# Gathered rows scaled two tiles ahead, gathers paced by transposed tiles, and six routing parts in a routed feed-forward

## What was changed

In the layers after the first, tile i+2 is scaled in step i instead of tile i (tiles 0 and 1 are scaled ahead of the loop as before). Gather t (t from 4) is issued only once tile t-4 of its layer has been transposed. In the last layer the gather of the residual rows of tile t waits until t pieces have been added. The sorted tiles are routed in six parts, with tile 15 alone in the last, and the steps behind the loop follow suit. Some of the matmuls that only keep TensorE busy are fewer or moved.

```diff
-    PARTS = [(0, 4), (4, 8), (8, 11), (11, 14), (14, 16)]
+    PARTS = [(0, 4), (4, 8), (8, 11), (11, 13), (13, 15), (15, 16)]
...
-                    elif t == 4:
-                        pool.wait_ge(s["source_ready"], 2 * layer + 2)
+                    elif t >= 4:
+                        if t == 4:
+                            pool.wait_ge(s["source_ready"], 2 * layer + 2)
+                        pool.wait_ge(s["xT_mm"], layer * NT + t - 3)
                     g.indirect_dma_start(
                         out=xin[:, t, :], out_offset=None, in_=region,
...
                 for t in range(NT):
+                    pool.wait_ge(s["y_ready"], (L - 1) * PIECES + t)
                     g.indirect_dma_start(
                         out=yrows[0][:, t, 0:D], out_offset=None, in_=x2_rows,
...
                     evac_yT(layer, NT - 1)
-                    exponentials(layer + 1, 3)
                     exponentials(layer + 1, 4)
+                    exponentials(layer + 1, 5)
...
             for q in range(4):
-                stay_warm(banks[7], 8)
+                stay_warm(banks[7], 2)
                 ranks(0, q)
...
                     ranks(r, 3)
-                    stay_warm(banks[7], 6)
+                    stay_warm(banks[7], 3)
                     ranks(r, 4)
+                    stay_warm(banks[7], 4)
+                    ranks(r, 5)
                     stay_warm(banks[7], 34)
...
                 def step(i):
-                    if layer > 0 and 2 <= i < NT:
-                        scale(layer, i)
+                    if layer > 0 and i + 2 < NT:
+                        scale(layer, i + 2)
...
                 if routes:
-                    choose(r, 3)
-                    weigh(r, 3)
                     largest(r, 4)
                     put(r, 3)
                     choose(r, 4)
                     weigh(r, 4)
+                    largest(r, 5)
                     put(r, 4)
+                    choose(r, 5)
+                    weigh(r, 5)
+                    put(r, 5)
```

## The computation

```python
def _unipool_layer(xt, router, W1, W2):      # xt 2048x128, W1 16x128x512, W2 16x512x128
    probs = jax.nn.softmax(xt @ router, axis=-1)
    w, idx = jnp.max(probs, axis=-1), jnp.argmax(probs, axis=-1)
    def body(acc, params):
        w1, w2, i = params
        h = jax.nn.silu(xt @ w1) @ w2
        return (acc + jnp.where(idx == i, w, 0.0)[:, None] * h, None)
    out, _ = jax.lax.scan(body, jnp.zeros_like(xt), (W1, W2, jnp.arange(16)))
    return out
# _L0_ffn_ref: xt = layernorm(x); for router in routers: xt = _unipool_layer(xt, router, W1, W2)
# x = x + xt
```

## The kernel as it stood

| what | before |
|---|---|
| median of 3 runs | 706.57 us |
| profiled execution, its own time | 701.39 us |
| its span | 699.6 us |
| PE busy | 525.8 us (75%) |
| DVE busy | 335.9 us (48%) |
| ACT busy | 298.5 us (43%) |
| POOL busy | 213.8 us (31%) |
| mean granted clock of PE | 0.894 |

### Its profile

One profiled execution on the slowest core, in us unless ns is written; L12 is line 12 of the kernel. 1 busy time (PEld: TensorE's weight loads), 2 busy tenths in 40 slices (PEclk: granted clock), 3 DMA queues, 4 the chain that ended last, 5 costly groups with the idle time before them and its releaser, 6 DMA issues.

```text
span 699.6 us, 16660 instructions
## 1 busy us (share of the span) xinstructions
PE 525.8 (75%) x5941; PEld 438.4 (63%) x5941; DVE 335.9 (48%) x928; ACT 298.5 (43%) x785; POOL 213.8 (31%) x267
## 2 busy tenths in 40 slices
PE   2799999987795479997557799755789885437893
PEld 2477777765462379983456798344679744436893
DVE  3577778775854035564323456522335552113473
ACT  1467677776330156551224455122445412113561
POOL 7323222202026720034720003472000447630053
PEclk9999999999987679999659999967999986658997
DMA  4866666340201200001100000110000101110010
GB/s 119 260 216 202 202 201 203 142 173 2 61 13 50 50 13 2 1 26 40 46 15 1 1 2 25 40 51 13 1 1 2 33 31 51 46 27 1 1 39 24
DMA packets 30079, 42.51 MB, mean 61 GB/s; under 512 B 5552, under 2 KB 23344, under 8 KB 27952
## 3 DMA queue, kind: packets, MB, share of 16 engines
q10 hardware_dynamic: 2304, 17.30, 7.1%
q1 hardware_dynamic: 22576, 13.38, 6.4%
q0 software_dynamic: 5120, 10.76, 5.3%
HBM read 17.70 MB, written 23.72 MB: 59 GB/s over the span
## 4 chain that ended last, share of the span: by engine, by line
PE 52%; issue 16%; DVE 11%; ACT 7%; another core or an unknown queue 6%; POOL 3%; DMA 2%; DVEq 1%; ACTq 0%; POOLq 0%
PE bank L872 15%; PE bank L889 13%; PE bank L691 5%; PE bank L672 4%; ACT pp L579 3%; PE bank L650 2%; PE bank L861 2%; DVE pp L1221 2%; DVE xin L1166 2%; DVE ppT L1005 2%; POOL expert_rows L360 1%; PE bank L644 1%; PE bank L809 1%; PE bank L840 1%
## 5 line engine op out<-in xcount | busy, mean ns | idle before, releaser
L1221 DVE SCALAR_TENSOR_TENSOR pp<-pp,bank 128x512 f32<-128x512 f32 x124 | 85.3, 688 | 217.7 <-ACT pp L579 177.2
L889 PE MATMUL bank<-w,pp 128*128 x992 | 148.9, 297 | 14.9 <-issue 10.5
L872 PE MATMUL bank<-vm,ppT 128*128 x992 | 153.1, 304 | 0.4 <-ACT vm L570 0.4
L889 PEld LDWEIGHTS bank<-w,pp 128*128 128x128 f32 x992 | 132.0, 207 | 20.0 <-issue 17.9
L360 POOL DMA_INDIRECT expert_rows<-yrows,place_i x64 | 62.5, 976 | 261.8 <-DVE place_i L1151 244.8
L872 PEld LDWEIGHTS bank<-vm,ppT 128*128 128x128 f32 x992 | 136.8, 214 | 2.6 <-issue 0.7
L579 ACT ACTIVATE pp<-bank 128x512 f32<-128x512 f32 x124 | 74.2, 598 | 143.1 <-PE bank L872 82.7
L567 ACT COPY ppT<-w 128x512 f32 x124 | 76.7, 619 | 46.7 <-DVE piece_tile L1184 30.5
L861 PE MATMUL bank<-ident,xin 128*128 128x128 f32 x64 | 23.6, 369 | 96.1 <-DVE xin L1166 73.6
L861 PEld LDWEIGHTS bank<-ident,xin 128*128 128x128 f32 x64 | 10.0, 157 | 108.9 <-DVE xin L1166 83.6
L372 POOL DMA_INDIRECT xin<-expert_rows,source_i x64 | 61.1, 955 | 28.1 <-issue 17.7
(11 more groups left out here) (180 smaller groups left out, 635.1 us busy)
## 6 DMA issues: line engine op xcount, KB each, us to landing
expert_rows<-yrows ACTq DMA_DIRECT2D x16, 1056.0 KB, 5.3
w<-in_L_ffn_W_dram SPq DMA_DIRECT2D x32, 256.0 KB, 5.6
cx<-in_ctx_dram SPq DMA_DIRECT2D x16, 128.0 KB, 5.1
x_rows<-xs SPq DMA_DIRECT2D x1, 1024.0 KB, 5.0
expert_rows<-yrows,place_i POOLq DMA_INDIRECT x64
xin<-expert_rows,source_i POOLq DMA_INDIRECT x64
xs<-in_x_dram SPq DMA_DIRECT2D x1, 768.0 KB, 5.9
xs<-in_x_dram SPq DMA_DIRECT2D x1, 256.0 KB, 3.0
```

The source lines that it names most:

```text
L872: last = mm(banks[2 + j % 2][:, c * P:(c + 1) * P], w1_piece[:, j % 2, c * P:(c + 1) * P], xT[:, ds(tile_of[j] * P, P)], start=True, stop= ...
L889: last = mm(banks[6 + j % 2][:, 0:D], hh[:, j % 2, c * P:(c + 1) * P], w2[:, ds(e * FF + c * P, P)], start=(c == 0), stop=(c == FC - 1))
L1221: v.scalar_tensor_tensor(hh[:, j % 2, :], th[:, j % 2, :], 1.0, banks[2 + j % 2][:, :], ALU.add, ALU.mult).then_inc(s["h_ready"], 1)
```

## Timing with the edit

Faster: a run takes 13.3% less time than it did.

The changed kernel takes 610.62 us (median of 4 runs, 606.87 to 617.03), against 704.44 us before (4 runs, 699.62 to 711.03): ratio 0.867, 95% interval 0.8583 to 0.8757. The time lies inside the stated range; the saving is 94 us where 80 were forecast. Ratios leave out runs that lie over 1.5% above the fastest of their kernel.

The account below looks back on a forecast made before the run. In each layer's sorted pass PE is fed one 128-row tile per step, and the wait that ends last decides the step. Savings of 36 + 36 + 8 = 80 us from 706.6 gave 627 us, range 600 to 660.

Parts of the forecast that it names:

- The steady step: Steps 7 to 16 of layers 1 to 3: 3.22 to 1.90 us, 11.9 us a layer, 36 us in three.
- The gain at the heads: Steps 2 to 7, layer 1: 28.85 to 17 us; 12 us a layer, 36 in three, plus 8 in layer 0.
- the fetch reading: Layer heads: ScalarE's 6.96 us wait in layer 1 read as instruction fetch queued behind back-to-back gathers; such waits sum to 49.5 us.
- the step of the prediction that paced gathers stop when an engine stalls: Layer heads: paced gathers run at most four ahead, so a stalled engine stops them and is released sooner.
- The six parts: Routing: last scatter shorter by one of 0.96 us, but an added round of small operations; counted 0, within 3 us a layer.
- The 80 us: Whole kernel: forecast saving, 36 us steady steps plus 36 us heads of three layers plus 8 us layer 0.
- The strongest way to the other side: Sorted pass: gathers land over 6 us after release, steps stay 3.2 us, head stalls spread out: 706 us; same given 0.03.

## Review

### Why the prediction was right in direction and range, and where its steps missed

**The cause.** The kernel went from 704.4 to 610.6 us by two gains in the layers. Scaling each gathered tile two tiles ahead took the serial chain "output of the previous piece, scaling, transpose" off TensorE: the step fell from 3.22 to 1.90 us, and tiles 0 to 15 of layers 1 and 2 by 17.7 us each (48.7 us with pacing alone, 30.9 and 31.0 with both). Pacing the gathers by transposed tiles took out the stall that a stream of sixteen back-to-back gathers brings to the head of every layer, with most of the low clock behind it: 9.5 to 12 us a layer in layers 1 and 2 (59.8 and 58.2 us fell to 48.7 with pacing alone; 30.9 and 31.0 went back to 42.8 and 42.5 us when it was taken out of the changed kernel). Whole kernels say the same: 657.2 us with pacing alone, 645.1 us with everything but pacing, 610.6 with all. They also show an overlap: pacing is worth 47.6 us alone (from 704.8, the kernel before measured beside it, to 657.2) and 34.5 us beside the rest (645.1 to 610.6). Most of it is in the last layer, told below.

**The steady step** of layers 1 to 3 was forecast to fall from 3.22 to 1.90 us, and is 1.90. I counted nine such steps, 11.9 us a layer; between tiles 7 and 15 there are eight, and the traces show 25.8 us before and 15.2 after: 10.6 us a layer.

**The gain at the heads** was undersized. The five steps from 2 to 7 of layer 1 took 28.85 us before. I forecast 17 us, fearing that a good part of the stall and of the low clock would stay; they take 12.2. That is 16.7 us gained in layer 1 (15.0 in layer 2) and not 12, and layer 0 gained 10.9 and not 8. The low clock goes with the idling: the granted clock was 0.50 over 30 us of the head of layer 1, and is 0.62 over 9 us and then 1.00 (with pacing alone 0.68 over 15 us and then 1.00).

**What the gathers hold up** was named wrongly. I took the wait for an instruction fetch of ScalarE that queues behind them. That it hangs on the stream is shown: with four more gathers in a layer the kernel before took 731.6 us, ScalarE's wait in layer 1 grew from 6.96 to 10.49 us, and in layer 0 ScalarE copied the first tile 20 us after its transpose. But the fetch reading doesn't hold. By the kernel's code each of the waits in question is one for a signal of TensorE, and two engines with programs of their own see it late at one time. In the changed kernel's timeline of layer 0 the first tile is transposed at 236.69; ScalarE, which copies it, and GpSimd, whose fifth gather waits for the same signal (its row numbers were written at 224.36), both start over 3 us after its 0.47 us are over:

```profile
236.69 0.47 PE L864 MATMUL bank<-ident,xin 128*128 128x128 f32 x1 [10.43 <-DMA xin<-expert_rows,source_i]
...
240.28 0.27 ACT L573 COPY vm<-bank 128x128 f32<-128x128 f32 x1 [15.68 <-remote]
...
241.00 0.94 POOL L374 DMA_INDIRECT xin<-expert_rows,source_i  x1 [2.14 <-remote]
```

Here the step of the prediction that paced gathers stop when an engine stalls did come: four went out, none for 3 us, and ScalarE was released 1.4 us after the fourth had been issued (237.91 + 0.94).

In the last layer of the changed kernel ScalarE waits for tile 15 and VectorE for an output of TensorE, and both are released within 0.1 us, in the midst of the gathers of the residual rows:

```profile
555.87 0.27 PE L864 MATMUL bank<-ident,xin 128*128 128x128 f32 x1
...
564.40 0.27 ACT L573 COPY vm<-bank 128x128 f32<-128x128 f32 x1 [4.63 <-remote]
564.49 0.35 DVE L1236 SCALAR_TENSOR_TENSOR yrows<-bank,wpiece,yrows 128x128 f32 x1 [4.50 <-remote]
...
568.50 0.94 POOL L398 DMA_INDIRECT yrows<-x_rows,token_i  x1 [0.30 <-issue]
...
572.09 0.60 ACT L582 ACTIVATE pp<-bank 128x512 f32<-128x512 f32 x1 [7.42 <-remote]
```

The queues speak against a fetch as well. The page of the kernel before sums up the packets of fetched code:

```profile
q8 instruction: 52, 0.85, 0.5%
q14 instruction: 27, 0.22, 0.1%
```

The Trainium skill ("Runtime: NRT & Kernel Launch", Instruction fetch mechanics) says that each engine's code is refilled in blocks of 16 KiB by a DMA queue of its sequencer. The first row agrees with that size (0.85 MB in 52 packets are 16 KB each), the second doesn't (0.22 MB in 27 are 8 KB each), and there the measurement decides. Asked stretch by stretch, the trace of before has no packet of either queue from 326 to 370 us, while the wait of 6.96 us ends at 355.47; the trace of the kernel with four more gathers has none from 231 to 262 us, around its delay of 20 us. Small register reads are out too: with all of them replaced by fixed numbers, layers 0 to 2 still took 43.4, 55.9 and 56.4 us from tile 0 to tile 15, against 43.2, 59.8 and 58.2. Why TensorE's signals come late under a stream of GpSimd's indirect DMAs, or whether it is TensorE's work that ends late, stays open: the ends of matmuls in the profile are modelled, and no run here told the two apart.

**The six parts** were forecast at nothing, within 3 us a layer. With them alone the kernel took 708.2 us against 704.8 (ratio 1.0031, 0.9991 to 1.0071), and the stretches between layers grew by 1.1 to 2.3 us. That held.

**The last layer** I had passed over. Its sixteen gathers of residual rows are a second back-to-back stream. In the kernel before it stalled the layer inside its sixteen tiles, with 14.1 us from tile 5 to tile 6, most of it a wait of ScalarE:

```profile
609.17 0.48 PE L861 MATMUL bank<-ident,xin 128*128 128x128 f32 x1 [3.17 <-DVE xin L1166]
...
618.58 0.94 POOL L395 DMA_INDIRECT yrows<-x_rows,token_i  x1 [0.30 <-issue]
620.39 0.60 ACT L579 ACTIVATE pp<-bank 128x512 f32<-128x512 f32 x1 [10.44 <-remote]
```

Now the tiles are done by then, and it stalls the pieces behind them: from tile 15 to the end took 43.0 us before and 59.4 after, with the span between 556 and 574 us holding 5.6 us of TensorE work. So of the 46.6 us that layer 3 gains in its tiles 16.4 are given back. From its first tile to the end the traces show 120.7 us before, 109.2 with pacing alone, 87.5 with everything but pacing and 90.6 with all: pacing gains 11.5 us there alone and nothing beside the scaling ahead. The wait that the change puts on these gathers doesn't spread them: without it the kernel took 614.1 us, a ratio to before of 0.8648 (0.857 to 0.8726) against 0.867 (0.8583 to 0.8757). By the time the last gather of the layer and the numbers in it are there, the condition is met for fourteen of the sixteen; only the last two wait for VectorE.

**What the sum left out.** The 80 us counted 24 us for the last layer, whose two parts came to 46.6 us gained and 16.4 given back, and nothing ahead of layer 0. There 71.5 us became 68.7 from the last product of attention to the first tile; it took 67.0 to 69.7 us in the three traces with fewer keep-busy matmuls before layer 0, and 71.5 to 73.7 in the five without. No run changed these alone. That 80 and 94 us lie so close is luck in part.

**The strongest way to the other side**, gathers that land too late for the scaling that stands ahead of the products, so that steps stay at 3.2 us, did not come. From the first steady step of layer 1 on TensorE has no gap: its busy time is 22.00 us in the 22 us from 342 to 364.

### What to carry to other kernels

Where a small operation feeds the next step of a pipeline from behind the previous step's output, move it as many steps ahead as the data are there: the steady step then is that of the engine that bounds it, and a stage that lacks the operation shows the value beforehand. Issue GpSimd's indirect DMAs no faster than they are used, above all at the head of a stage: in this kernel the back-to-back stream cost 47.6 us that the same gathers, paced, did not, and the idle head of a layer ran at half the clock (0.50 over 30 us). After such a change look for the next back-to-back stream, since a stall that was hidden in one stage turns up in the next.

### What the hardware showed that I had not expected

- While indirect DMAs of 128 rows go out every 1.25 us, ScalarE, VectorE and GpSimd can start on a signal of TensorE late: by 3 to 9 us after the profile's end of the matmuls in the rows read, once by 20, and the wait often ends only behind the stream. It isn't constant: between 552 and 556 us of the changed kernel three such DMAs go out and the steps stay at 1.90 us.
- The same gathers, spaced to one per 1.90 us step, cost nothing that the trace shows (22.00 us busy in 22).
- Reading piece and expert numbers into registers, and addressing by them, costs 0.12 us in a step of 3.22 us, and 3 to 4 us between layers, as the run without them shows (3.10 us, and 58.8 to 58.9 against 62.0 to 62.9 us).
